# PV product of an attention layer divided by query columns, and a context copy moved ahead of an exponential

### What does this kernel compute?

```
q, k, v = proj(W_Q), proj(W_K), proj(W_V)      # 16 heads of dimension 8
q, k    = rotary(q), rotary(k)
attn    = softmax(q @ k.T / sqrt(8))           # 512 x 512 per head and batch
ctx     = attn @ v
out     = x + ctx @ W_O.T + moe(xn)            # 8 experts, the best 2 per token
```

### Which lines change?

PV is made in two parts. `values(0)` makes the query columns 0 to 255 for all four heads and stands behind `maxima(0, 0)`, ahead of the uses of slot A. `values(1)` makes columns 256 to 511 and stands where PV stood. The waits of PV move to `values(0)`, its signal to `values(1)`. The start flag is set only on the first half of a group's first key block. On ScalarE the context copy moves ahead of exponential 0.

```diff
+                def values(half):
+
+                    n = STEPS * b + s - 1
+                    if not 0 <= n < STEPS * B:
+                        return
+                    pb, ps_ = (b if s else b - 1) % 2, (s - 1) % STEPS
+                    pg, pk = ps_ // NT, ps_ % NT
+                    cols = slice(L // 2 * half, L // 2 * (half + 1))
+                    if half == 0:
+                        pe.wait_ge(probs_made, at(4 * (n + 1), 4 * STEPS, d))
+                        if pk == 0 and n >= NT:
+                            pe.wait_ge(ctx_copied, at(n // NT, GROUPS, d))
+                        if pk == 0 and pg == 0:
+                            pe.wait_ge(v_placed, at(n // STEPS + 1, 1, d))
+                    for j in range(G):
+                        last = nc.tensor.matmul(ps_ctx[32 * j:32 * j + 32, cols], v_st[pb][:, pk, G * pg + j, :],
+                                                probs[:, 4 * (ps_ % 2) + j, cols], start=(pk == 0 and half == 0),
+                                                stop=(pk == NT - 1), skip_group_check=True)
+                    if half == 1:
+                        last.then_inc(pv_done, 1)
+
                 score(0)
                 maxima(0, 1)
                 score(1)
                 maxima(0, 0)
+                values(0)
                 for u in uses(b, s, "A"):
                     shared(b, u, d)
...
-                n = STEPS * b + s - 1
-                if 0 <= n < STEPS * B:
...
-                    for j in range(G):
-                        last = nc.tensor.matmul(ps_ctx[32 * j:32 * j + 32, :], v_st[pb][:, pk, G * pg + j, :],
-                                                probs[:, 4 * (ps_ % 2) + j, :], start=(pk == 0), stop=(pk == NT - 1))
-                    last.then_inc(pv_done, 1)
+                values(1)
...
+                n = STEPS * b + s - 1
+                if n >= NT and n % NT == 0 and n // NT <= GROUPS * B:
+                    copy_context(n // NT - 1, b, d)
                 if live:
                     exps(0, 1)
                 for u in uses(b, s - 1, "B"):
                     shared(b, u, d)
-                n = STEPS * b + s - 1
-                if n >= NT and n % NT == 0 and n // NT <= GROUPS * B:
-                    copy_context(n // NT - 1, b, d)
                 if live:
                     exps(1, 4)
```

### What did one profiled run look like?

One profiled execution on the slowest core, in us unless ns is written; L12 is line 12 of the kernel. 1 busy time (PEld: TensorE's weight loads), 2 busy tenths in 40 slices (PEclk: granted clock), 3 DMA queues, 4 the chain that ended last, 5 costly groups with the idle time before them and its releaser, 6 DMA issues.

```text
span 678.6 us, 11964 instructions
## 1 busy us (share of the span) xinstructions
PE 571.7 (84%) x3580; PEld 256.0 (38%) x3581; DVE 488.5 (72%) x870; ACT 398.1 (59%) x844; POOL 255.2 (38%) x403
## 2 busy tenths in 40 slices
PE   4447888889889888898888888888999999999783
PEld 2222222322222222132222222123888888888421
DVE  6977588788878879998877888886444444444375
ACT  1003576776776876678677678776444444444491
POOL 4341006104312500613665666660334444343341
PEclk9855799999999999999999999999999999999896
DMA  6775050660462355162065047110111212121283
GB/s 177 156 158 91 1 105 7 156 123 9 118 123 52 96 94 104 44 128 66 18 157 123 24 111 165 41 46 24 56 56 56 61 54 58 54 62 51 68 213 116
DMA packets 63939, 58.06 MB, mean 86 GB/s; under 512 B 7196, under 2 KB 59932, under 8 KB 62348
## 3 DMA queue, kind: packets, MB, share of 16 engines
q1 hardware_dynamic: 59576, 48.63, 31.8%
q0 software_dynamic: 4320, 8.89, 4.2%
HBM read 28.78 MB, written 28.32 MB: 84 GB/s over the span
## 4 chain that ended last, share of the span: by engine, by line
PE 63%; ACT 15%; DVE 12%; issue 3%; DMA 3%; SPq 1%; ACTq 0%; DVEq 0%
PE ps L587 16%; PE ps L620 13%; ACT probs L713 12%; PE ps L544 11%; PE ps L641 7%; DVE negm L908 5%; PE ps L495 4%; PE ps L630 3%; ACT ctx_sb L753 2%; PE ps L557 2%; PE ps L491 2%; DMA k_st<-terms 2%; PE ps L474 1%; DVE rope_a L893 1%; DVE x_sb L1061 1%
## 5 line engine op out<-in xcount | busy, mean ns | idle before, releaser
L908 DVE TENSOR_REDUCE negm<-ps 128x2 f32<-128x1024 f32 x256 | 310.2, 1220 | 68.5 <-PE ps L557 65.6
L713 ACT ACTIVATE probs<-ps 128x512 f32<-128x512 f32 x512 | 281.2, 599 | 117.7 <-PE ps L544 117.2
L544 PE MATMUL ps<-q_st,k_st 51*128 51x512 bf16 x512 | 171.6, 392 | 43.0 <-ACT probs L713 36.3
L557 PE MATMUL ps<-k_st,q_st 48*128 48x512 bf16 x512 | 171.4, 404 | 8.0 <-DVE negm L908 7.9
L587 PE MATMUL ps<-probs,v_st 128*32 128x512 f32 x1024 | 139.7, 618 | 2.2 <-ACT ctx_sb L753 1.3
L544 PEld LDWEIGHTS ps<-q_st,k_st 51*128 51x128 bf16 x512 | 36.4, 94 | 208.7 <-ACT probs L713 170.0
L1251 POOL DMA_INDIRECT results<-v_stage,y_to x71 | 68.1, 959 | 110.9 <-DVE v_stage L1081 108.2
L620 PE MATMUL ps<-w_sb,xn 128*128 x284 | 97.5, 467 | 0.0
L1088 DVE TENSOR_TENSOR parts<-rest,ps 128x352 f32<-128x352 f32 x71 | 37.0, 521 | 80.7 <-PE ps L620 79.9
L1171 POOL CAST msplit<-negm 128x16 bf16<-128x16 f32 x32 | 6.8, 212 | 227.4 <-DVE negm L908 227.4
L775 ACT COPY parts<-ps 128x256 f32<-128x256 f32 x71 | 26.4, 372 | 87.2 <-PE ps L630 87.2
(11 more groups left out here) (152 smaller groups left out, 531.1 us busy)
## 6 DMA issues: line engine op xcount, KB each, us to landing
terms<-parts SPq DMA_DIRECT2D x32, 192.0 KB
q_st<-terms SPq DMA_DIRECT2D x16, 384.0 KB, 5.6
k_st<-terms SPq DMA_DIRECT2D x16, 384.0 KB, 8.5
slots<-blank SPq DMA_DIRECT2D x12, 387.0 KB, 6.6
xt<-slots SPq DMA_DIRECT2D x71, 64.5 KB, 1.8
terms<-parts SPq DMA_DIRECT2D x32, 128.0 KB
w_sb<-in_w SPq DMA_DIRECT2D x16, 176.0 KB
x_sb<-in_x SPq DMA_DIRECT2D x8, 256.0 KB, 4.8
```

The costliest lines, as they stand in the source:

```text
L544: nc.tensor.matmul(score_bank(b, s, j), k_st[par][own, h // 2, kb * P:(kb + 1) * P], q_st[par][own, h // 2, :], start=True, stop=True).the ...
L557: last = nc.tensor.matmul(ps_m[:, 2 * half + hh, :], q_st[mb][own, 2 * mg + pr, qb * P:(qb + 1) * P], k_st[mb][own, 2 * mg + pr, :], start ...
L713: nc.scalar.activation(probs[:, n % 8, :], score_bank(b, s, j), ACT.Exp, scale=float(HD) ** -0.5).then_inc(probs_made, 1)
L908: nc.vector.tensor_reduce(negm[:, g % 2, qb, 2 * pr:2 * pr + 2], ps_m[:, 2 * half:2 * half + 2, :], axis=AX.X, op=ALU.max, negate=True).th ...
```

### How long did it take before?

| What | Value |
|---|---|
| median of 3 timed runs | 679.47 us |
| the profiled execution, its own time | 680.46 us |
| its span, first to last instruction | 678.6 us |
| TensorE matmul busy | 571.7 us, 84% of the span |
| VectorE busy | 488.5 us, 72% |
| ScalarE busy | 398.1 us, 59% |
| GpSimd busy | 255.2 us, 38% |
| mean granted TensorE clock | 0.948 of full speed |

### Did it help?

| | before, beside it | changed |
|---|---|---|
| median (lowest to highest) | 679.02 us (678.17 to 679.96, 4 runs) | 659.58 us (656.55 to 663.05, 4 runs) |
| profiled execution, its span | 680.46 us, 678.6 | 658.67 us, 656.8 |
| mean granted clock of TensorE | 0.948 | 0.954 |

A forecast was written before the change was run, and what follows sets the result against it. Bound by a loop between engines, VectorE full only in routing. Savings 11.3 (batches 0, 1, 2, 5), 2.0 (3, 4), 3.6 (6), 1.3 (behind the expert loop) sum to 18.2 us: median 661.3, range 648 to 675.

The forecast's parts named there:

- plain steps: Steps without a use (7, 8, 15): only the second half of PV stays in the loop, 2.94 to 2.52 us, -0.42 each.
- X = 0.57: Time half a PV holds TensorE: 0.43 us streaming plus 0.14 fixed; bounds 0.50 and 1.00, working upper end 0.65.
- the slower rival: Half a PV holds TensorE 0.75 us, uncovered in slot A of 11 steps with uses: +11 us, 691; chance 0.12.
- `ctxT`: Steps 2, 6, 10, 14, four transposes in slot A: 3.12 us against 2.94, +0.18 each, including a wait for exponential 3.
- step 4: `out` in slot A and `v1` in B, plus 0.30 for a late `score(1)`: 4.28 us against 3.83, +0.45.
- step 5: Context copy leaves the loop and `values(0)` hides behind the wait for the `v1` copy: 3.71 us now, -0.87.
- step 9: Early context copy, `values(0)` 0.25 us late, `maxT` behind it: 2.79 us against 3.43, -0.64.
- Step 1: ScalarE has the `xnT` copy and the context copy ahead of exponential 0: 3.43 us, unchanged.
- Step 0: Step with the `xnT` use, counted as TensorE's work: 2.82 us against 2.94, about -0.1.
- The first rival: Only loop-bound steps without a use gain; steps with uses end where they do today: 10.5 us saved, 669; chance 0.2.
- The term of -2.6: Batch 0's saving of 2.6 us, against 2.9 for a regular batch, because TensorE starts there at the half clock.
- mrow DMAs: Four transfers behind the later `mrow` copy take 4.65 us with one tile; scores need them 5.65 into the step, so hidden.

### Why the prediction came out as it did

**The number.** It came closer than its terms, and part of that is luck. The medians are 19.4 us apart, forecast 18.2. In the profiled pair it is 21.8, and the terms miss on both sides: batch 0 by 4.1 and batches 1, 2 and 5 by 1.7 in all, batches 3 and 4 by 1.1 and batch 7 by 0.4 too small, against 0.8 in batch 6, 2.0 behind the loop and 0.9 up to step 2 of batch 0 the other way.

**What bounds the kernel.** The loop of scores, exponentials and PV set the length, as I said, and plain steps shortened by the forecast 0.42. The forecast loop is still there: in steps 7 and 8 the fourth score starts at 1.62, just after exponential 1 has ended (1.57). But the 0.2 that I gave `values(0)` to spare is not. `score(1)` comes late, behind exponential 3 of the step before, so `values(0)` ends at 1.35 in step 7 and 1.28 in step 8 instead of 1.10, and a second path, through both halves on TensorE (0.46 + 2.06 = 2.52), is as long as the loop. With 128 columns first the loop alone decides and gives what my sum does, 2.94 - 0.99 + 0.79, measured 2.73; with 384 first the third score comes later still, and the steps grow where I forecast a gain.

**X = 0.57.** Right in size: 0.57 for 256 columns, 0.35 for 128, 0.79 for 384, which is 0.14 and 0.84 ns for each column and pass. The lower end, 0.50, and the slower rival, 0.75, are excluded. I had charged the fixed part "to each half" without a cause.
**The steps.** Predicted and measured: plain 2.52 and 2.51, `ctxT` 3.12 and 3.04, step 3 -0.42 and -0.37, step 4 4.28 and 4.15, step 5 2.91 and 2.90 (3.78 less 0.87), step 9 2.79 and 2.76, step 13 2.99 and 2.87, steps 11 and 12 together -0.32 and -0.35. Step 1, which I left at 3.43, came to 3.32. Step 0 was a miss: forecast 2.82, measured 2.98 in all divided kernels with halves of 256. I had counted TensorE's work alone, and at 128 first it falls to 2.80, so there too it is exponential 3 of the step before and not TensorE. The sum was -3.5 a batch instead of -2.9, the terms of the `ctxT` steps and of steps 1, 4 and 13 each too dear by about 0.1.

**The first rival** (only steps without a use gain, 669) is refuted by steps 5, 9 and 13, which gave 0.87, 0.68 and 0.56. But it named the right danger: without the early copy these steps lose, and the division gives nothing.

**Batch 0.** The term of -2.6 measured -6.7. Of that, 2.3 came in step 2, which ran at the lower clock in the profiled execution before (5.45). The division is not needed for that: the kernel with the early copy alone has 3.60 there, and a clock of 1.00 from 70 to 74 us, while those with the whole PV early and with both halves at the end have 0.50 in the same four. When the clock first rises differs from kernel to kernel. The other 4.4 are in steps 3 to 15, more than the 3.5 of a regular batch, mostly since step 4 has no `out` use in the first batch and gains 0.42 as a plain step does, which my term left out.

**The mrow DMAs "just stay hidden".** Once they did not. In batch 6 a score waits for them, in the timeline of TensorE and in the chain of waits:

```profile
402.90 0.39 PE L544 MATMUL ps<-q_st,k_st 51*128 51x512 bf16 x1 [1.52 <-DMA q_st<-mrow]
```

```profile
398.73 4.12 DMA q_st<-mrow
```

The last of the four transfers of 3 KB took 4.12 us to land; in most groups it takes 1.7. SyncE's timeline shows what was issued around it:

```profile
396.63 2.75 SPq L385 DMA_DIRECT2D q_st<-mrow  x4
399.42 0.42 SPq L398 DMA_DIRECT2D w_sb<-in_w  x1
```

and the DMA issues from 396 to 403 us (what, queue, count) what GpSimd sent meanwhile:

```profile
slots<-rows,slot POOLq DMA_INDIRECT x5
```

The loads of `w_sb`, up to 176 KB each, were issued behind the four small transfers on the same queue, not ahead of them, while the last was still on its way; the indirect transfers of GpSimd run beside them all the time. My working had left almost nothing: the copy's end at 0.9 and 4.65 for the transfers (with a tile behind) make 5.55, against the 5.65 at which the scores need them. The real margin was larger, since the 4.65 had a tile in it: in batch 6 the scores came due 5.55 into the step, and with a usual landing the rows would have been there at 4.7. A landing later by 2.4 used it up. This is why batch 6 gave 2.8 and not more: in the second profile of the changed kernel the last transfer lands after 2.1, the wait is missing and batch 6 takes 44.93 (-4.3), though the same transfers are issued there. What delays the landing in one execution and not in the other is open; no run left the loads or the indirect transfers out.

**Behind the loop.** Forecast -1.3, measured +0.7: the direction was wrong. VectorE's closing sums did lose the wait of 1.35. But they start later, on a load of the experts' results. VectorE, and the chain of waits:

```profile
625.80 1.14 DVE L1071 SCALAR_TENSOR_TENSOR x_sb<-y_first,r_w,x_sb 128x128 f32<-128x128 f32 x4 [5.61 <-DMA q_st<-results]
```

```profile
618.60 7.17 DMA q_st<-results
```

From the first score behind the loop to the first sum it was 8.6 us before and is 10.2; it waited 3.78 for that load, and now 5.61. I had looked only at the last wait of that stage and took the first for given. The load is issued as soon after the loop as before, 3.0 us, and lands later. In every profile with the two parts of PV apart that first wait is 5.2 to 5.6. In the three others (copy alone, both halves at the end, whole PV early) it is 3.8 to 3.9, as before, so it goes with two parts at two places and not with divided columns as such. Why the load of 512 KB lands later there is open: no run takes the load apart from the attention steps beside it.

**Batches 3 and 4.** -3.1 instead of -2.0. VectorE is full in the routing, as forecast, and the steps there (9 of batch 3 to 0 of batch 4) even grew by 1.2. The steps behind them gave 2.8 and the first nine of batch 3 gave 1.5, which my working had put at nothing.

### What carries over to other kernels?

Take the longest product out of a loop between engines by dividing it and giving one part a place where its operands are ready and the other engine is still busy; but look first at what the early part waits for, since its wait moves forward with it (here the context copy: the division gives -1.0 us without moving it, the move alone -10.8, both -19.4). Cut so that the early part plus what stands beside it keeps the next producer on time, and let the late part cover the consumer's backlog; where steps differ, the cut can differ (50.46 against 50.73 us a batch, 650.2 against 654.0 in all, with `maxT` ahead in both). The two parts cost a fixed amount twice only when scores stand between them (1.14 against 1.00 us). And compare the lengths of the steps before giving a difference of 2 or 3 us in the whole time to an edit.

### What did the runs show of the hardware?

- A matmul of 32 stationary columns in four strips, divided into two of half the query columns, cost nothing extra while the halves stood together (1.00 us for 16 of 256 columns as for 8 of 512), and 0.14 us when scores stood between. Ahead of `maxT` (12 stationary columns) half a PV held TensorE 0.43, ahead of a score or of `ctxT` (128 stationary columns) 0.57.
- The expert loop, which no edit touches, took 167.9 us before and after the change, 166.2 in the kernel with 128 columns first, and 168.8 to 169.1 in the four profiles with `maxT` ahead or both halves at the end. The granted clock in its first ten microseconds goes with it: 0.83 in the changed kernel, and in the kernels with 128 first and with `maxT` first:

```profile
445.45:455.45 10.00, 9.46 (x49) 6.97 (x50) 4.41 (x18) 3.92 (x11) 1.97 (x2) 1.00 0.21 55
```

```profile
441.68:451.68 10.00, 9.46 (x33) 6.17 (x34) 3.34 (x14) 2.65 (x8) 0.66 (x1) 0.69 0.16 40
```

- The granted clock of TensorE differs between executions of the same kernel. In the second profile of the changed kernel it fell to half near 272 us, in the stretch with routing, and stayed there to 279; in the six microseconds up to 273 TensorE was idle about 1.5 (busy 4.48):

```profile
267.00:273.00 6.00, 4.48 (x42) 1.27 (x34) 5.83 (x11) 3.01 (x6) 3.39 (x4) 0.93 0.38 95
```

```profile
273.00:279.00 6.00, 6.00 (x37) 1.67 (x36) 4.68 (x7) 2.74 (x6) 0.91 (x4) 0.50 0.64 172
```

Step 0 of batch 4, in it, took 5.23 us against 3.94 in the first profile, where the clock stayed up; other parts of the two executions made up for it (spans 656.6 and 656.8). The kernel before ran from 675.63 to 683.00 us. So two profiled executions can differ by a few us without a change, and the medians decide.
